# Q, K and V made transposed for four batches at a time, their bf16 terms passed on through DRAM

**Trace summary.** How to read it: one execution, slowest core, us unless ns; L and a number is a source line. 1 busy time by engine, 2 the same in 40 slices (tenths; PEclk the granted TensorE clock), 3 DMA queues, 4 the chain that set the end, 5 groups by cost and what they waited for, 6 DMA issues and landing times. The chain is left out here.

```text
span 809.0 us, 17194 instructions
## 1 busy us (share of the span) xinstructions
PE 709.5 (88%) x5631; PEld 633.6 (78%) x5631; DVE 603.2 (75%) x1216; ACT 532.6 (66%) x1062; POOL 481.5 (60%) x857
## 2 busy tenths in 40 slices
PE   3799999999859999999999436999997999999696
PEld 3799999999846667776765235998887999899695
DVE  3688778878658888888886584887775878687484
ACT  4777777777456767776775114777685778686482
POOL 3365665665544555555553256677766776676763
PEclk9799999999969999999999656999998999999899
DMA  8555555554000111111111065676665677676420
GB/s 251 165 179 175 167 169 174 180 160 154 1 1 30 41 47 41 46 41 42 41 43 47 26 215 171 215 249 207 197 210 192 186 244 228 221 231 208 133 73 2
DMA packets 62504, 109.24 MB, mean 135 GB/s; under 512 B 9521, under 2 KB 44592, under 8 KB 62416
## 3 DMA queue, kind: packets, MB, share of 16 engines
q1 hardware_dynamic: 54624, 94.55, 36.8%
q0 software_dynamic: 6976, 13.30, 5.2%
q10 hardware_dynamic: 816, 0.30, 0.1%
HBM read 98.92 MB, written 14.42 MB: 140 GB/s over the span
## 5 line engine op out<-in xcount | busy, mean ns | idle before, releaser
L128 DVE TENSOR_TENSOR w_lo<-w_in,w_hi 128x512 fp32r<-128x512 f32 x138 | 118.7, 862 | 0.0
L1137 ACT ACTIVATE hidden<-wide,b_cols 128x256 f32<-128x256 f32 x184 | 77.0, 469 | 51.9 <-PE wide L134 51.9
L132 PE MATMUL bank<-w_hi,hidden_hi 128*128 128x256 f32 x368 | 107.9, 293 | 0.0
L132 PE MATMUL wide<-slotT_hi,w_hi 128*128 128x256 f32 x368 | 104.5, 284 | 1.4 <-DVE slotT_lo L128 1.4
L133 PE MATMUL bank<-w_lo,hidden_hi 128*128 128x256 f32 x368 | 105.7, 287 | 0.0
L134 PE MATMUL bank<-w_hi,hidden_lo 128*128 128x256 f32 x368 | 105.5, 287 | 0.0
L133 PE MATMUL wide<-slotT_lo,w_hi 128*128 128x256 f32 x368 | 104.4, 284 | 0.0
L134 PE MATMUL wide<-slotT_hi,w_lo 128*128 128x256 f32 x368 | 104.2, 283 | 0.0
L377 ACT ACTIVATE dots_hi<-wide,inv_norm 128x384 fp32r<-128x384 f32 x96 | 55.9, 582 | 51.6 <-PE wide L134 49.9
L1040 POOL DMA_INDIRECT out<-finished,scatter_ids x46 | 55.7, 1211 | 50.5 <-POOL scatter_ids L1037 34.4
L1017 POOL DMA_INDIRECT normed<-normed_rows,gather_ids x46 | 63.3, 1377 | 35.5 <-POOL gather_ids L1028 35.5
(11 more groups left out here) (201 smaller groups left out, 2155.3 us busy)
## 6 DMA issues: line engine op xcount, KB each, us to landing
w_in<-in_L_ffn_W SPq DMA_DIRECT2D x46, 1024.0 KB, 5.6
xT_in<-in_xT SPq DMA_DIRECT2D x32, 512.0 KB, 3.6
xin<-in_x SPq DMA_DIRECT2D x32, 512.0 KB, 3.5
residual_rows<-row SPq DMA_DIRECT2D x32, 128.0 KB, 1.7
normed_rows<-row SPq DMA_DIRECT2D x32, 128.0 KB, 1.7
b_rows<-in_L_ffn_b SPq DMA_DIRECT2D x23, 128.0 KB, 4.9
hb_all<-in_tok_wT SPq DMA_DIRECT2D x4, 256.0 KB, 6.6
qT<-max_T SPq DMA_DIRECT2D x64, 4.0 KB, 1.7
```

Of the source, the lines that this page charges most:

```text
L128: return nc.vector.tensor_tensor(dst, src, hi_part.bitcast(fp32), ALU.subtract)
L132: nc.tensor.matmul(acc, a_hi, b_hi, start=first, stop=False)
L1137: last = nc.scalar.activation(hidden[:, c, :], wide[:, p, (c % 2) * SLOT_TOKENS:(c % 2 + 1) * SLOT_TOKENS], ACT.Silu, bias=b1_cols[k][:, c ...
```

**Starting point.**

- time, median of 3 runs: 811.77 us (810.28 to 811.82)
- the profiled execution: 810.71 us, span 809.0 us
- busy over the span: PE 88%, DVE 75%, ACT 66%, POOL 60%
- PE busy, 230 to 440 us (block 2): 201.42 of 210 us
- DVE, ACT, POOL busy, 230 to 440 us: 179.75, 143.13, 118.21 us
- DVE, ACT, POOL busy, 40 to 200 us (block 1): 128.60, 120.29, 96.23 us
- DMA share and rate, 40 to 200 us: 0.56, 172 GB/s
- DMA share and rate, 230 to 440 us: 0.12, 39 GB/s

**Reference program.**

```python
dots = einsum('bsf,bntf->bnst', x[:, 0], x[:, 1:]); sim = dots / n1 / n2
aligned = einsum('bnst,bntf->bnsf', sim, x[:, 1:])
h = concat([x[:, 0], aligned]).reshape(B, S, 4 * 256) @ W.T + b

xn = layernorm(h)
Q = (xn @ Wq + bq).reshape(B, S, 16, 16); K = xn @ Wk + bk; V = xn @ Wv + bv
scores = einsum('bqhd,bkd->bhqk', Q, K) / 4
h = h + einsum('bhqk,bkd->bqhd', softmax(scores), V).reshape(B, S, 256) @ Wo + bo

xn = layernorm(h)
gate = softmax(xn @ Wg + bg); e = argmax(gate)
h = h + gate[e] * (silu(xn @ W1[e] + b1[e]) @ W2[e] + b2[e])
```

**Modification.** Block 1 collects the normalised, transposed rows of four batches (512 columns). Q, K and V are then made with the weights as the stationary side, so that their features lie on partitions: three tiles of 128 features (tile 0 holds V and K, tiles 1 and 2 hold eight heads of Q each), each with six products of 512 columns, one tile per step. ScalarE rounds a tile to bf16, VectorE forms the rest and its bf16 rounding, GpSimd the third term; SyncE stores the terms, six times per tile, into `q_terms` and `k_terms` in DRAM, in the row order that the scores want. V is transposed back by TensorE. Block 2 no longer splits, transposes or copies Q and K; it loads the 96 rows of four batches in five transfers. There the value product, its transposes, the output product and the small transposes get a PSUM bank each, the pipeline has one step less, and the two rows of maxima go by one transfer that ScalarE's queue issues instead of two from SyncE's.

```diff
 block 1
+                def store_terms(g, n):                        # sync
+                    i = TILES * g + n
+                    sp.wait_ge(low_done, i + 1)
+                    for slot in range(TERMS):
+                        rows = slice(slot * DK, (slot + 1) * DK)
+                        if n == 0:
+                            sp.dma_start(k_terms[g, rows], terms[n][K_ROWS, K_TERM[slot], :]).then_inc(terms_stored[n], 16)
+                        else:
+                            heads = slice((n - 1) * (P // DK), n * (P // DK))
+                            sp.dma_start(q_terms[g, rows, heads], terms[n][:, Q_TERM[slot], :]).then_inc(terms_stored[n], 16)
...
+                    gp.tensor_tensor(terms[n][:, 2, :], rest[i % 2][:, :], terms[n][:, 1, :],
+                                     ALU.subtract).then_inc(low_done, 1)
...
-                def qkv(b):                                   # tensor
-                    for c in range(KC):
-                        last = split_products(qkv_ps[:, 0:QKV], xnT_hi[k][:, c, :], xnT_lo[k][:, c, :],
-                                              qkv_w_hi[:, c, :], qkv_w_lo[:, c, :], c == 0, c == KC - 1)
+                def qkv_tile(g, n):
+                    i, k = TILES * g + n, g % 2
+                    if n == 0:
+                        pe.wait_ge(xnT_lo_done, GROUP * (g + 1))
+                        pe.wait_ge(qkv_w_split, 1)
+                    if n == 1:
+                        wait(pe, v_done, g)
+                    else:
+                        wait(pe, rest_done, i - (1 if n == 0 else TILES - 2))
+                        wait(pe, vT_done, g + (1 if n else 0))
+                    for c in range(KC):
+                        cols = slice(n * P, (n + 1) * P)
+                        last = split_products(qkv_ps[n % 2][:, 0:GW], qkv_w_hi[:, c, cols], qkv_w_lo[:, c, cols],
+                                              xnT_hi[k][:, c, :], xnT_lo[k][:, c, :], c == 0, c == KC - 1)
+                    last.then_inc(qkv_ready, 1)
+                def v_transposes(g):
+                    pe.wait_ge(vT_done, g + 1)
+                    pe.wait_ge(rest_done, TILES * g + 2)
+                    for j in range(GROUP):
+                        last = nc.tensor.transpose(qkv_ps[1][:, j * DK:(j + 1) * DK], vT[:, j * P:(j + 1) * P],
+                                                   ident[0:DK, 0:DK])
...
+                def terms_high(g, n):                         # scalar
...
+                    if n == 0:
+                        wait(act, v_back, g)
+                        nc.scalar.activation(vT[:, :], qkv_ps[0][V_ROWS, 0:GW], ACT.Identity,
+                                             bias=qkv_bias[V_ROWS, 0:1]).then_inc(vT_done, 1)
+                    nc.scalar.activation(terms[n][:, 0, :], qkv_ps[n % 2][:, 0:GW], ACT.Identity,
+                                         bias=qkv_bias[:, n:n + 1]).then_inc(high_done, 1)
...
-                    nc.vector.tensor_tensor(qkv_all[:, b, :], qkv_ps[:, 0:QKV], qkv_bias[:, :],
-                                            ALU.add).then_inc(qkv_stored, 1)
+                def terms_rest(g, n):                         # vector
+                    nc.vector.scalar_tensor_tensor(out=rest[i % 2][:, :], in0=qkv_ps[n % 2][:, 0:GW], scalar=qkv_bias[:, n:n + 1],
+                                                   in1=terms[n][:, 0, :], op0=ALU.add, op1=ALU.subtract).then_inc(rest_done, 1)
+                    dve.wait_ge(rest_done, i + 1)
+                    nc.vector.tensor_copy(terms[n][:, 1, :], rest[i % 2][:, :]).then_inc(mid_done, 1)
 block 2
+                def load_part(g, n):                          # sync
+                    k = g % NQ
+                    if g >= NQ:
+                        sp.wait_ge(sT_ready[1], GROUP * (g - NQ + 1))
+                    if n == 0:
+                        sp.dma_start(kT[k][0:SROWS, :], k_terms[g]).then_inc(group_loaded[k], 16)
+                    heads = slice(n * HEADS // CHUNKS, (n + 1) * HEADS // CHUNKS)
+                    sp.dma_start(qT[k][0:SROWS, heads, :], q_terms[g, :, heads, :]).then_inc(group_loaded[k], 16)
...
-                def q_transposes(half, b, k):                 # tensor
-                    for n in range(HH):
-                        last = nc.tensor.transpose(q_ps[half][0:SROWS, n, :],
-                                                   q_parts[k][:, half * HH + n, :, :].rearrange("p t d -> p (t d)"), identb[:, :])
...
+                for t in range(B + LAG2 + 1):                 # LAG2 = 4, was 5
+                    if 0 <= t - 3 < B:
+                        values_back(t - 3)
+                    if 0 <= t - 2 < B:
+                        scores_T(0, t - 2)
+                        scores_T(1, t - 2)
+                    if 0 <= t - 3 < B:
+                        context_transposes(t - 3)
+                    if 0 <= t - 1 < B:
+                        max_transpose(t - 1)
+                    if t < B:
+                        scores(0, t)
+                    if 0 <= t - 3 < B:
+                        output_product(t - 3)
+                    if 0 <= t - 4 < B:
+                        xn2_transposes(t - 4)
+                    if t < B:
+                        scores(1, t)
+                    if 0 <= t - 2 < B:
+                        values(t - 2)
+                    if 0 <= t - 4 < B:
+                        gate(t - 4)
...
-                        nc.scalar.copy(q_parts[k][:, :, 0:3, :],  # scalar
...
-                        nc.scalar.copy(q_parts[k][:, :, 3:5, :],
...
+                    act.wait_ge(maxT_copied, b + 1)
+                    act.dma_start(qT[g % NQ][SROWS:SROWS + MPARTS, :, j * P:(j + 1) * P], max_T[k][:, :]).then_inc(max_rows[k], 16)
+                for t in range(B + LAG2 + 1):
+                    if 0 <= t - 2 < B:
+                        exp_half(0, t - 2)
+                    if 0 <= t - 3 < B:
+                        context_copy(t - 3)
+                    if 0 <= t - 1 < B:
+                        max_copy(t - 1)
+                    if 0 <= t - 2 < B:
+                        exp_half(1, t - 2)
+                    if 0 <= t - 4 < B:
+                        xn2T_copy(t - 4)
+                    if 0 <= t - 2 < B:
+                        values_copy(t - 2)
...
-                        nc.vector.tensor_copy(kT[(u - 1) % 4][0:SROWS, :], small_bf[0:SROWS, 0:P]).then_inc(kT_copied, 1)
...
-                        nc.vector.tensor_copy(qT[(u - 1) % 4][0:SROWS, 0:HH, :], q_ps[0][0:SROWS, :, :]).then_inc(qT_copied[0], 1)
...
-                        nc.vector.tensor_copy(qT[(u - 1) % 4][0:SROWS, HH:HEADS, :], q_ps[1][0:SROWS, :, :]).then_inc(qT_copied[1], 1)
```

**After the run.** The edit cost 5.5% of the run time.

| | before | after |
|---|---|---|
| time, median | 811.02 us (808.36 to 811.82, 4 runs) | 855.46 us (853.97 to 857.1, 4 runs) |
| span of the profiled execution | 809.0 us | 852.3 us |

The ratio is 1.0554, with a 95% interval of 1.0517 to 1.0592: the kernel became 44 us slower. The two timelines can be cut at the same events: the last `h` that VectorE writes in the token mixer, the first maximum of the scores, the first maximum of the fifth batch and that of the last batch, the 32nd.

What follows compares the result with a forecast made beforehand. The prediction took TensorE to bound the first part and a closed chain across engines to bound attention. 811.8 + 11 - 12 + 11 - 2 gave about 819 us; it predicted 818, between 803 and 831.

Steps and rivals of the forecast that it cites:

- +11 for block 1: First part: TensorE sets the pace; wider Q, K, V products and V transposes cost 1.4 us per group, eight groups.
- +11 between the blocks: Between the parts: last three tiles through product, rounding, remainders, store and load, about 9 us before they meet, 2 behind.
- -12 in attention: Attention: a batch falls from 6.56 to 6.1 to 6.3 us; 31 x 0.4 saves about 12 us.
- -2 at the end: End of the kernel: the drain is some 2 us shorter.
- The loop in attention: Attention: a chain from value transposes through second exponential to value copy closes, 6.1 to 6.3 us against TensorE's 5.6.
- The transfer issued from ScalarE: Attention: the new transfer issued from ScalarE's queue adds 0.1 to 0.3 us to the chain of a batch.
- The other side: Attention: loop doesn't close, TensorE limits at 5.6 us, saving 30 us, kernel near 801 us; chance of over 0.2% faster 0.27.

**Why the prediction was wrong.**

The main cause is one instruction: the transfer of the two rows of maxima, which the change issues from ScalarE, stands between two instructions of the loop that sets the pace of attention. With that transfer back on SyncE's queue alone, the kernel took 834.06 us instead of 855.46, about 21 of the 44 us. The second cause is the hand-over between the blocks, 19.6 us longer where 11 were forecast.

The forecast was 818 us, between 803 and 831. Its terms, +11 for block 1, +11 between the blocks, -12 in attention and -2 at the end, add up to 819.8, not quite the 819 and 818 that were written. Measured, by the span, were +10.3, +19.6, +12.4 and +1.0. That it would be slower was right, and so was the loop that would close in attention; the prices of two steps were not, and the start of attention was not priced at all.

**The loop in attention: right.** The claim was that without the Q transposes TensorE's 5.6 us a batch would not be reached, because a chain closes: transposes of the values, transposed scores, both exponentials with two copies between them on ScalarE, second scores, value product, its copy. It closes: a batch takes 6.78 us in the profile of after, with TensorE busy for 122.79 of 140 us and waiting at two places of the chain.

**The transfer issued from ScalarE: the step that failed, and the largest cause.** It was put at 0.1 to 0.3 us a batch. In the profile of after the second exponential starts 0.76 us after the copy of the maxima that stands before it (345.11 to 345.87), and 0.62 us of that is the issue of the transfer. So a batch became longer than before (6.80 instead of 6.58 us from batch 5 to 32) where 6.1 to 6.3 was forecast. With that one transfer and the wait ahead of it in SyncE's stream and no other line changed, a batch took 6.19 us: 16.4 us less from batch 5 to 32, and 3.3 us less in the first five. This is shown. That 6.19 lies in the forecast's 6.1 to 6.3 is in part luck: that sum had the transfer in it and gives 6.0 without, and the loop that closes at 6.19 no longer waits for the second exponential, but runs through TensorE's own work behind the first. The kernel before had paid the same issue time (SyncE spent 1.14 us on its two transfers), but in a stream that the loop doesn't run through; that row of its trace gave 0.57 us for one issue and was not used.

**The hand-over through DRAM: forecast 11 us, measured 19.6.** Before, 15.15 us lie between the last `h` and the first maximum; after, 34.75. Three stretches grew. From the last low part of the normalised rows (233.75) to the last third term (243.71) the last group's three tiles take 10.0 us, where Q, K and V had taken 2.4; these 7.6 us more nearly use up the 9 us that were forecast for products, rounding, remainders and stores together. Some 2 of the 10.0 us are the clock, by an estimate: TensorE had waited 3.5 us for the last normalised rows, and then one product of 512 columns followed the other after 0.43 us until 237.8 and after 0.23 us from 238.2 on, with a granted clock of 0.66 on average (234 to 240 us) and 1.00 later. Then come the stores: eighteen of them stand one behind the other in SyncE's stream, the last twelve with 0.66 us each, and block 2 begins 9.6 us after the last third term, where before it began 0.4 us after the last Q, K and V. With the last group's stores left out (and the maxima on SyncE) the first maximum came 8.9 us earlier and the kernel took 823.07 us instead of 834.06. What the forecast missed is again the issue: it names one store as a step and has no price for eighteen issues. That the issue and not the DMA engines is the limit is shown in part: they were busy for 0.57 of the time from 244 to 254 us, and with six of the stores on a second queue the stretch fell from 9.6 to 7.4 us, with the engines nearly full (0.97) in the last 1.4 us of issuing. The Trainium skill says in "DMA: Bandwidth & Descriptors", section "Issuing engines are not separate DMA queues", that issuing from several engines saves only the issue time, "which is usually small relative to the DMA itself". For one store the trace agrees, 0.66 us of issue beside 2.4 us to landing (median); but twelve in a row last 7.87 us, and there the time saved is not small. The first load, 9.4 us from the start of block 2 to the first scores, was forecast well, 2 us longer than before against 2.7 measured: before, the splitting and transposing of Q and K had needed 6.7 us there (226.07 to 232.77). The load of the second group is issued right behind it (from 255.54) and shares the DMA engines with it; what the first would take alone was not tested.

**Block 1: the sum right, by luck.** Forecast 11 us longer, measured 10.3, but by two errors that cancel. From the first to the last `h` it grew by 14.2 us; four batches in the middle grew by 2.1 us and not by 1.4, with TensorE waiting for normalised rows from GpSimd (7.7 us in 160, before 0.3), whose stream got the third terms. And the first `h` came at 23.81 us instead of 27.66, which was not foreseen. That the third terms cause the waits is read from the order of GpSimd's stream and was not tested.

**The start of attention: not priced.** The first five batches took 27.48 us instead of 20.85. Half of it is the transfer of the maxima again: the first one stood behind half of the third group's load and TensorE waited 3.4 us for it, and with the transfer in SyncE's stream, ahead of that load, the five took 24.18 us. In that run as in the changed kernel TensorE ran at its lower clock there (0.50 until 280 us and until 285), after 21 us almost without work. Six idle products on TensorE before the first scores lifted the clock only for one batch, so what the clock costs, and where the other 3.3 us come from, stays open.

**The end: not readable.** The drain was forecast 2 us shorter, and the stretch behind the first maximum of the last batch measured 1.0 longer. It holds the unchanged experts as well, and over the five profiled kernels with the change it was between 370.5 and 377.6 us.

**The other side** was that the loop would not close and the kernel end near 801 us. The loop closed.

**What to carry to other kernels.**

A DMA issue is work of the engine whose stream it stands in: before moving one, read from the profile how long the issuing queue is held for a transfer of that shape, and put it where the stream has idle time, never between two instructions of the loop that sets the pace. Removing work from the busiest engine, or from the loop itself, is worth only the distance to the next loop: with the issue moved to SyncE 0.84 us came off the old path and 0.59 off a batch, since another path then closed later. Find that loop by adding the instructions that wait for one another across engines, and price every instruction in it, the issues included. And a stage that is batched and passed through DRAM pays for its last batch in the open, product, rounding, stores and load one behind the other; count the issues there, not only the bytes.

**What the runs showed of the hardware.**

- A transfer of 8 KB from 32 partitions into 2 held ScalarE's and SyncE's stream equally long, 0.62 and 0.61 us; a store of 128 KB in rows of 1 KB held SyncE for 0.66 us, and ScalarE for 0.81 us while SyncE issued beside it.
- The twelve stores of 128 KB issued from one queue kept the DMA engines busy for 0.62 of the 7.87 us of their issue, at 171 GB/s; with six of them on a second queue the share reached 0.97 at 295 GB/s in the last 1.4 us of issuing.
- One issue from ScalarE, with the wait for the copy ahead of it, kept the next activation back by 0.76 us in all; without it the next activation started before the copy ahead of it had ended (343.59 against 343.68).
- With idle products ahead of attention TensorE's granted clock was 0.94 from 258 to 262 us, where it was busy throughout, and 0.50 (1.2 GHz) from 266 us on, after a stretch in which it was busy for 1.23 of 4 us; the changed kernel had 0.50 from 254 to 285 us.
